# Gate unit of a blockwise FFN: another order of ScalarE's copies of partial sums and high parts

**Trace summary.** The page is one execution under the profiler, slowest core; times in us unless marked ns, Lnnn a source line. Parts: engine busy times, 40 slices in busy tenths (PEclk is TensorE's granted clock), DMA queues, the critical chain, the costliest instruction groups (busy, mean ns, idle before and its releaser), DMA issues.

```text
span 1582.9 us, 23577 instructions
## 1 busy us (share of the span) xinstructions
PE 1525.8 (96%) x8204; PEld 1243.6 (79%) x8204; DVE 794.6 (50%) x1249; ACT 530.1 (33%) x1093; POOL 851.7 (54%) x658
## 2 busy tenths in 40 slices
PE   6999899999999999989999999999999999999998
PEld 5676688888888887778778778778778778778776
DVE  5666516235154177676256256256256256246346
ACT  3334423222122233333343333343343343343342
POOL 0000320211211302187897897797797797797795
PEclk9999999999999999999999999999999999999999
DMA  9663220110100100011111111211111111121112
GB/s 371 249 246 141 108 79 1 53 53 26 53 26 26 54 1 20 8 47 47 60 53 46 60 53 46 60 53 46 60 54 46 60 60 45 54 65 41 53 60 106
DMA packets 41798, 110.42 MB, mean 70 GB/s; under 512 B 4672, under 2 KB 4800, under 8 KB 39328
## 3 DMA queue, kind: packets, MB, share of 16 engines
q1 hardware_dynamic: 41328, 109.07, 19.9%
q10 hardware_dynamic: 432, 0.82, 0.2%
HBM read 105.68 MB, written 4.19 MB: 69 GB/s over the span
## 4 chain that ended last, share of the span: by engine, by line
PE 60%; POOL 19%; issue 9%; DVE 6%; ACT 4%; DMA 1%; POOLq 0%; SPq 0%; ACTq 0%; DVEq 0%
PE ps L1202 26%; POOL b_lo L485 10%; PE ps L834 8%; PE ps L836 7%; PE ps L835 7%; POOL s_sum L494 5%; PE ps L865 3%; POOL b_lo L490 2%; PE ps L912 2%; ACT b_hi L739 2%; POOL hid L547 2%; PE ps L888 2%; PE ps L1040 1%; PE ps L840 1%; ACT att_p L669 1%
## 5 line engine op out<-in xcount | busy, mean ns | idle before, releaser
L485 POOL TENSOR_TENSOR b_lo<-blk,b_hi 128x512 fp32r<-128x512 f32 x180 | 239.0, 1336 | 75.7 <-ACT b_hi L739 75.7
L454 POOL TENSOR_TENSOR w_lo<-raw,w_hi 128x2048 fp32r<-128x2048 f32 x18 | 83.5, 4641 | 325.7 <-ACT w_hi L604 325.7
L1606 DVE TENSOR_TENSOR x<-ps,x 128x1024 f32<-128x1024 f32 x210 | 242.2, 1211 | 0.0
L1202 PE MATMUL ps<-xT_hi,b_hi 128*128 128x512 f32 x480 | 188.8, 393 | 2.2 <-DVE x L1509 2.2
L1202 PE MATMUL ps<-xT_lo,b_hi 128*128 128x512 f32 x480 | 187.1, 390 | 0.0
L1202 PE MATMUL ps<-xT_hi,b_lo 128*128 128x512 f32 x480 | 186.8, 389 | 0.0
L1580 DVE TENSOR_TENSOR hid<-ps,kept 128x512 f32<-128x512 f32 x60 | 41.5, 692 | 252.0 <-PE ps L1202 174.9
L1222 PE MATMUL ps<-b_hi,b_hi 128*128 128x512 f32 x420 | 166.4, 396 | 0.0
L1222 PE MATMUL ps<-b_lo,b_hi 128*128 128x512 f32 x420 | 163.8, 390 | 0.0
L1222 PE MATMUL ps<-b_hi,b_lo 128*128 128x512 f32 x420 | 163.6, 390 | 0.0
L485 POOL TENSOR_TENSOR b_lo<-s_sum,b_hi 128x512 fp32r<-128x512 f32 x105 | 138.2, 1316 | 30.5 <-ACT b_hi L739 30.5
(11 more groups left out here) (167 smaller groups left out, 3263.9 us busy)
## 6 DMA issues: line engine op xcount, KB each, us to landing
blk<-in_blocks SPq DMA_DIRECT2D x180, 256.0 KB, 2.6
ctx<-in_ctx SPq DMA_DIRECT2D x64, 512.0 KB, 9.7
raw<-in_w SPq DMA_DIRECT2D x19, 1024.0 KB, 4.8
x<-in_x SPq DMA_DIRECT2D x8, 512.0 KB, 4.1
out<-x SPq DMA_DIRECT2D x16, 256.0 KB, 2.6
xn<-in_ext ACTq DMA_DIRECT2D x3, 128.0 KB, 7.8
mask<-in_mask ACTq DMA_DIRECT2D x1, 288.0 KB, 6.5
extT<-in_ext_t ACTq DMA_DIRECT2D x1, 128.0 KB, 4.5
```

What stands on the lines that cost most here:

```text
L454: pool.tensor_tensor(w_lo[wslot][:, :], raw[slot][:, :], w_hi[wslot][:, :].bitcast(F32), ALU.subtract).then_inc(split_done[slot], 1)
L485: pool.tensor_tensor(b_lo[slot][:, :], src[:, :], b_hi[slot][:, :].bitcast(F32), ALU.subtract).then_inc(block_lo, 1)
L1202: mm = pe.matmul(ps[:, bank, :], stat[a], moving[b], start=first and m == 0, stop=(s == 3 and m == 2), skip_group_check=True)
L1606: dve.tensor_tensor(part, ps[:, bank:bank + 2, :], part, ALU.add).then_inc(down_added, 1)
```

**Old kernel.**

| | us or share |
|---|---|
| median of 3 runs | 1587.67 (1585.09 to 1589.56) |
| profiled execution, its own time | 1584.72 |
| its span | 1582.9 |
| TensorE busy | 1525.8 (96%) |
| GpSimd busy | 851.7 (54%) |
| VectorE busy | 794.6 (50%) |
| ScalarE busy | 530.1 (33%) |
| granted TensorE clock | 0.996 |

**Computes.**

```python
x = x + xattn(layernorm(x), ctx, mask)                 # 32 x 32 tokens, 1024 wide
x = x + causal_attention(layernorm(x), Wq, Wk, Wv, Wo) # 16 heads of 64
h = layernorm(x)
gate = einsum('bsd,hd->bsh', h, w_gate)                # 1024 -> 4096
up   = einsum('bsd,hd->bsh', h, w_up)
x = x + einsum('bsh,dh->bsd', silu(gate) * up, w_down) # 4096 -> 1024
```

**Patch.** The calls in the first part of `chunk`, on ScalarE, are put in another order; nothing is added or left out. The second copy (`keep(c, 0, 1)`) now stands ahead of `block_high(c, 8)` instead of behind it, and the third (`keep(c, 0, 2)`) ahead of `block_high(c, 9)` and `block_high(c, 10)`. The waits on products 1, 3 and 5 are gone, since one on a later product covers them: blocks 8, 10 and 12 now wait for products 2, 4 and 6. Block 9 stands behind the wait on product 4 instead of 2. The SiLU of part 1 stands behind block 11, and the last calls are in the order block 12, SiLU of part 3, block 13.

```diff
             def chunk(c, last=False):
-                for place in range(7):
-                    if place in (0, 2, 4):
-                        keep(c, 0, place // 2)
-                    if place == 0:
-                        block_high(c, 6)
-                    after_product(c, place)
-                    block_high(c, 7 + place)
-                    if place >= 3:
-                        gate_part(c, place - 3)
+                keep(c, 0, 0)
+                block_high(c, 6)
+                after_product(c, 0)
+                block_high(c, 7)
+                keep(c, 0, 1)
+                after_product(c, 2)
+                block_high(c, 8)
+                gate_part(c, 0)
+                keep(c, 0, 2)
+                after_product(c, 4)
+                block_high(c, 9)
+                block_high(c, 10)
+                block_high(c, 11)
+                gate_part(c, 1)
+                gate_part(c, 2)
+                after_product(c, 6)
+                block_high(c, 12)
+                gate_part(c, 3)
+                block_high(c, 13)
                 for i in range(3):
                     keep(c, 1, i)
                     after_product(c, 7 + 2 * i)
```

**Forecast.** TensorE was taken to bound the loop, stopped in every chunk by the wait for ScalarE's copy of a partial sum. 1587.67 - 15.5 - 4.4 gave about 1568 us, range 1563 to 1576.

**Outcome.** The kernel now needs 1.4% less time.

| | before | after |
|---|---|---|
| median, us | 1586.49 (1585.09 to 1589.56, 4 runs) | 1564.79 (1564.08 to 1567.81, 4 runs) |
| span of the profiled execution, us | 1582.9 | 1562.3 |
| TensorE busy, 700 to 1500 us | 785.96 of 800 | 799.90 of 800 |

The ratio is 0.9864, with a 95% interval of 0.9843 to 0.9885: 21.7 us faster. The changed kernel's lines stand 10 further down in the file, so L1202 of before is L1212 here, and L1580 is L1590.

A forecast was written before the change was run, and what follows sets the result against it.

The forecast's parts named there:

- 15.5 us: At product 4 of each chunk, TensorE's wait for ScalarE's second copy goes: 15 x 1.0 to 1.1 = 15 to 16.5 us.
- 4.4 us: The third copy comes right behind its product, VectorE adds it sooner, and TensorE's smaller wait for that addition goes, 4.4 us.
- That product 4 waits for the second copy: The copy stands behind block 8's high part, which waits for GpSimd's sum, so product 4 starts 1.1 us late.
- the slow first matmul: The first matmul after product 4's wait took 0.50 us and not 0.39; the prediction did not count this.
- That nothing new stops TensorE: Third copy over at about 1120.4, ahead of block 9's sum (1120.58); block 12's high part about 1125.2, GpSimd's split about 1126.8.
- The way to a slower kernel: Later high parts starve GpSimd, whose lateness reaches TensorE in full: 1.4 us a chunk, 1609 us; slower given 0.02.

**Why the prediction was right in its sum and wrong in its terms.**

The prediction was 1568 us in a range of 1563 to 1576, and the changed kernel took 1564.79. It added up two gains, 15.5 us and 4.4 us, as if each stood by itself. That each can be had alone is wrong, and that their sum came out is in part luck.

**The main cause.** Each chunk of the loop lost 1.35 us because ScalarE works through its instructions in order, and both copies that TensorE needs, the second for product 4 and the third for product 6, stood behind high parts (those of blocks 8 and 9) that wait for sums from one unbroken run of GpSimd's work. With both copies moved ahead and nothing else changed the kernel took 1564.03 us against 1586.45. With the order left alone and the two high parts made free of the sums it took 1564.49. The Trainium skill, in "PSUM — Partial Sum Buffer", section "Engine vs sequencer instructions", says that the queues of ScalarE, VectorE and GpSimd are strict FIFO; the trace agrees, as ScalarE sat idle for 4.03 us before block 8's high part (1116.77), while the product that the copy behind it takes had ended at 1114.28.

**That product 4 waits for the second copy, 1.1 us late in each chunk: right.** The 15 waits of 15.0 us are gone in the changed kernel, and product 4 starts 0.22 us after the matmul before it. When the copy was put back alone, 14.7 us of the wait came back.

**That this wait is worth 15.5 us and VectorE's addition in front of product 6 another 4.4 us, added up: wrong.** This is the step that failed. Moving the second copy alone gave nothing (1587.24 us, ratio 1.0015), and all of the change without it gave nothing clear of the noise (1584.20 us, ratio 0.9995; 0.2 us a chunk in its trace); together they give 21.7 us. The two waits hang on the same chain through GpSimd. In the kernel before, it runs from GpSimd's sum over ScalarE's high part and third copy and VectorE's addition to TensorE's weight load and product 6:

```profile
1120.62 0.63 ACT L739 ACTIVATE b_hi<-s_sum 128x512 fp32r<-128x512 f32 x1 [2.73 <-POOL s_sum L494]
...
1122.20 0.58 ACT L762 ACTIVATE kept<-ps 128x512 f32<-128x512 f32 x1
```

```profile
1122.81 0.69 DVE L1580 TENSOR_TENSOR hid<-ps,kept 128x512 f32<-128x512 f32 x1 [5.08 <-ACT kept L762]
```

```profile
1123.56 0.19 PEld L1202 LDWEIGHTS ps<-xT_hi,b_hi 128*128 128x128 f32 x1 [0.26 <-DVE hid L1580]
```

```profile
1123.33 0.39 PE L1202 MATMUL ps<-w_hi,b_lo 128*128 128x512 f32 x1
1123.56 0.50 PE L1202 MATMUL ps<-xT_hi,b_hi 128*128 128x512 f32 x1
```

Product 6 began as soon as its addition let it: the idle time in front of its weight load was 0.26 us, and its matmul came only just on time. So when product 4 stops waiting, product 6 waits instead, in the run with the second copy alone for 17.9 us in all. The 4.4 us for which the weight loads wait for VectorE's addition by the page before were read as a small wait of its own; they were the sign of a second limit with no slack behind the first. The forecast of the time held only because the change lifts both.

**The sizes: too small by 1.8 us in the sum, with two errors that partly cancel, which is luck.** The wait at product 4 costs more than the 15.5 us counted. From the last matmul of product 3 (1116.62) to the eleventh after it (1120.38) took 3.76 us against 11 x 0.227 = 2.49, so 1.27 us a chunk or 19 us; the prediction named the slow first matmul (0.50 us) and left it out. The wait at product 6 costs less than the 4.4 us by which its weight loads were late, as these run ahead of the matmuls: its first two steps took 0.57 us (1123.56 to 1124.13) against 0.45, about 0.12 us a chunk or 2 us; the run with the second copy alone put back had chunks 0.2 us shorter than before, so 3 us. Together 21 to 22 us, against a fall of the span of 20.6. Of the 3.2 us between 1568 and 1564.79, 1.2 come from the median of before, 1587.67 us by three runs and 1586.49 by four.

**That nothing new stops TensorE: right.** In the changed kernel the third copy ends at 1110.55, ahead of the sum that ends at 1110.78. Block 12's high part now ends at 1116.02, and GpSimd comes to its split as the second of a pair that starts at 1115.74 and takes 2.54 us, so at about 1117.0: 1.0 us to spare. TensorE's busy time from 700 to 1500 us is 799.90 of 800.

**The way to a slower kernel, 1609 us by late high parts that starve GpSimd: did not come about.** GpSimd's chain share fell from 19% to 0. The run that moved only the two copies and left blocks 10 to 13 early took 1564.03 us, the change that delays them 1564.79. In the traces the delay costs 0.10 us a chunk (57.57 us for 57.47), and the first weight load of the down unit comes after 0.33 us of idle time and not 0.23 (1139.74 and 1140.47); why is not shown.

**What to carry to other kernels.**

A wait of the bounding engine is worth its length only up to the next wait that hangs on the same slow chain: here either copy alone gave next to nothing and both gave 21.7 us. Before adding up, move the first one away in thought and look at the rows behind it: a tiny wait in every turn of a loop, here 0.3 us of a weight load, can mark a limit with no slack, and then both have to be lifted together. Put work that the bounding engine waits for ahead of work that waits for a slower engine, or take the wait for the slower engine away.

**What the runs showed of the hardware.**

A longer wait of TensorE could cost more than its length. Behind waits of 0.89 to 1.18 us, one in each chunk from the second on, the granted clock stayed at 1.00: in the kernel before, with the second copy alone moved, and in the changed kernel with it alone put back. With the second copy moved still further back the waits were 1.93 us, and in 11 chunks the clock then fell to its lower level of 1.2 GHz for about eight matmuls: steps of 0.43 us, granted clock 0.59 over the 4.2 us from the first matmul after the wait, 1.6 us lost a chunk on top of the wait. In the last three of the 15 chunks of that trace the same wait was not followed by it, and in the first one a wait of 2.43 us was not.

The length of the wait alone does not decide. In the first chunk of the loop a wait of 1.91 us was not followed by the fall in the kernel before (granted clock 1.00), while one of 1.80 us was in the changed kernel with the second copy alone put back (0.59), and one of 2.16 us with the second copy alone moved (0.60). What decides was not tried.

The Trainium skill, in "TensorE: Matmul & The Clock Gate", section "Wait — 56ns, not 53.3ns?", has matmuls of 512 columns start 426.7 ns apart at the lower level and 215.7 ns apart at the upper. The steps of 0.43 us agree with the first; at the upper level this kernel, with a weight load for each matmul, shows 0.22 to 0.23 us (0.227 on average), a little more than the second.

Even a wait with the clock at 1.00 left a slow start: the first step after it took 0.34 us and the next ones 0.24, for 0.227, in all about 0.17 us.
